# A software pipeline over five engines: another cyclic order of all parts, and the ones of the key rows filled once and copied

## The diff under test

The parts of all engines are put in another order, and some move over the end of the loop body into the next iteration: the transposes of the context from one group behind to two, one third of the scores and the fourth of the transposed scores, the first half of the values, the fourth gate-up product, and on VectorE some quantising steps. RING follows. The statistics of the layer norm are taken in the iteration of the aggregation, ahead of it. The quantising passes over the weights in iterations 2 and 3 stand after the aggregation; before, they stood ahead of it. The loads of the score operands move from the end of an iteration to the start of the next. The ones of the key rows were filled by VectorE for all three buffers; now GpSimd fills buffer 0, and two transfers, issued on the queue behind the weight loads, copy it to buffers 1 and 2; TensorE waits for these copies where it waited for the fill.

```diff
         RING = [(9, o_ready, 1, 1),
-                (5, attn_ready, 2, 1),
-                (2, qf_ready, 4, 4),
+                (2, cT_lo, 1, 1),
+                (7, gu_act, 8, 6),
                 (7, gu_read, 4, 4),
                 (8, hqT_lo, 4, 1),
+                (2, qf_ready, 4, 4),
+                (5, attn_ready, 2, 1),
                 (2, kf_ready, 4, 4),
                 (5, attn_ready, 2, 2),
+                (8, hqT_lo, 4, 2),
                 (6, xqT_lo, 1, 1),
-                (8, hqT_lo, 4, 2),
+                (5, aT_lo, 1, 1),
                 (2, v_ready, 1, 1),
-                (5, aT_lo, 1, 1),
                 (8, hqT_lo, 4, 4),
                 (6, gu_read, 4, 1),
+                (5, x1_ready, 1, 1),
                 (6, gu_act, 8, 2),
-                (5, x1_ready, 1, 1),
                 (6, gu_read, 4, 2),
-                (1, cT_lo, 1, 1),
-                (6, gu_read, 4, 3),
                 (1, xnT_lo, 1, 1),
-                (6, gu_act, 8, 6)]
-        DN, OT0, QP, GU5, HT0, KP, OT1, XQT, HT1, VP, AT, HT2, GU0, GU1, OP, GU2, CT, GU3, XNT, GU4 = range(20)
+                (6, gu_read, 4, 3)]
+        DN, CT, GU4, GU5, HT0, QP, OT0, KP, OT1, HT1, XQT, AT, VP, HT2, GU0, OP, GU1, GU2, XNT, GU3 = range(20)
...
+            sp.wait_ge(setup_fill, 2)
+            ones = slice(SCORE_ROWS, SCORE_ROWS + MAX_ROWS)
+            for e in range(1, OPS_BUFS):
+                sp.dma_start(ks[ones, e], ks[ones, 0]).then_inc(ones_copied, 16)
...
+                if (g := group(it, 3)) is not None:
+                    load_ops(g)
...
-                if (g := group(it, 2)) is not None:
-                    load_ops(g)
...
+            nc.gpsimd.memset(ks[SCORE_ROWS:SCORE_ROWS + MAX_ROWS, 0], 1.0).then_inc(setup_fill, 1)
+            pool.wait_ge(setup_fill, 2)
...
-            nc.vector.memset(ks[SCORE_ROWS:SCORE_ROWS + MAX_ROWS], 1.0).then_inc(ones_ready, 1)
...
+                if (g := group(it, 4)) is not None:
+                    row_max(g, 1)
+                if (g := group(it, 8)) is not None:
+                    quantise_h(g, 5)
+                if (g := group(it, 7)) is not None:
+                    gate_C(g, 0)
+                if (g := group(it, 1)) is not None:
+                    statistics_x(g)
+                if (g := group(it, 8)) is not None:
+                    quantise_h(g, 6)
                 if (g := group(it, 7)) is not None:
                     gate_A(g, 1)
+                if (g := group(it, 8)) is not None:
+                    quantise_h(g, 7)
                 if (g := group(it, 2)) is not None:
                     low_part(xnT, XNT, xnT_hi, xnT_lo, g)
+                if (g := group(it, 8)) is not None:
+                    quantise_h(g, 8)
+                if (g := group(it, 6)) is not None:
+                    quantise_x(g, 0)
+                if (g := group(it, 2)) is not None:
+                    low_part(cT, CT, cT_hi, cT_lo, g)
+                if (g := group(it, 9)) is not None:
+                    result(g)
+                if (g := group(it, 8)) is not None:
+                    quantise_h(g, 9)
+                if (g := group(it, 6)) is not None:
+                    quantise_x(g, 2)
+                if (g := group(it, 4)) is not None:
+                    row_max(g, 2)
+                if (g := group(it, 6)) is not None:
+                    quantise_x(g, 3)
+                if (g := group(it, 6)) is not None:
+                    quantise_x(g, 4)
+                if (g := group(it, 7)) is not None:
+                    gate_C(g, 1)
+                if (g := group(it, 6)) is not None:
+                    quantise_x(g, 5)
+                if (g := group(it, 8)) is not None:
+                    hidden_low(g, 0)
+                if (g := group(it, 1)) is not None:
+                    aggregate(stats, mv, ln1, ln1_scale, g)
+                if (g := group(it, 6)) is not None:
+                    quantise_x(g, 6)
                 if it == 2:
                     quantise_weights(0)
                 if it == 3:
                     quantise_weights(1)
-                if (g := group(it, 8)) is not None:
-                    quantise_h(g, 8)
-                if (g := group(it, 8)) is not None:
-                    quantise_h(g, 9)
-                if (g := group(it, 6)) is not None:
-                    quantise_x(g, 0)
-                if (g := group(it, 1)) is not None:
-                    aggregate(stats, mv, ln1, ln1_scale, g)
-                if (g := group(it, 4)) is not None:
-                    row_max(g, 2)
...
-                if (g := group(it, 0)) is not None:
-                    statistics_x(g)
...
-            pe.wait_ge(setup_fill, 2)
-            pe.wait_ge(ones_ready, 1)
+            pe.wait_ge(setup_fill, 3)
+            pe.wait_ge(ones_copied, 16 * (OPS_BUFS - 1))
...
-                if (g := group(it, 5)) is not None:
-                    heads_T(g, 0, it)
+                    values(g, 0)
+                if (g := group(it, 5)) is not None:
+                    scores_T(g, 4)
+                if (g := group(it, 2)) is not None:
+                    context_T(g, it)
                 if (g := group(it, 9)) is not None:
                     down(g, 1, it)
                 if (g := group(it, 5)) is not None:
+                    scores_T(g, 5)
+                if (g := group(it, 7)) is not None:
+                    gate_up(g, 4, it)
+                if (g := group(it, 5)) is not None:
                     scores_T(g, 6)
                 if (g := group(it, 4)) is not None:
+                    scores(g, 2)
+                if (g := group(it, 4)) is not None:
                     max_T(g, 0)
+                if (g := group(it, 7)) is not None:
+                    gate_up(g, 5, it)
+                if (g := group(it, 5)) is not None:
+                    scores_T(g, 7)
+                if (g := group(it, 8)) is not None:
+                    hidden_T(g, 0, it)
...
                 if (g := group(it, 1)) is not None:
-                    context_T(g, it)
+                    xn_T(g, it)
                 if (g := group(it, 6)) is not None:
                     gate_up(g, 3, it)
-                if (g := group(it, 4)) is not None:
-                    values(g, 0)
-                if (g := group(it, 3)) is not None:
-                    scores(g, 2)
-                if (g := group(it, 4)) is not None:
-                    scores_T(g, 4)
-                if (g := group(it, 1)) is not None:
-                    xn_T(g, it)
-                if (g := group(it, 6)) is not None:
-                    gate_up(g, 4, it)
...
```

More of the change, by code:

```diff
@@ L144, in flamingo_block @@
         setup_fill = sem("setup_fill")
-        ones_ready = sem("ones_ready")
+        ones_copied = sem("ones_copied")
         setup_act = sem("setup_act")
@@ L399, in _ @@
                     load_x(g)
+                if (g := group(it, 3)) is not None:
+                    load_ops(g)
                 if (g := group(it, 9)) is not None:
                     store(g)
+                if (g := group(it, 5)) is not None:
+                    load_residual(g)
                 if (g := group(it, 2)) is not None:
                     send_q(g, 0)
-                if (g := group(it, 5)) is not None:
-                    load_residual(g)
                 if (g := group(it, 2)) is not None:
@@ L508, in _ @@
             for it in range(ITERS):
+                if (g := group(it, 6)) is not None:
+                    scale_of_squares(g, squares2, var_e2, neg2, rstd2, shift2, ln2, ln2_scale, xn2_ready)
+                if (g := group(it, 7)) is not None:
+                    product_C(g, 0)
                 if (g := group(it, 4)) is not None:
@@ L514, in _ @@
                     product_A(g, 1)
+                if (g := group(it, 7)) is not None:
+                    product_C(g, 1)
                 if (g := group(it, 1)) is not None:
                     scale_and_shift(g, ln1, ln1_scale, mv, var_e, neg, rstd, shift, xn_ready)
-                if (g := group(it, 7)) is not None:
-                    product_C(g, 1)
                 if (g := group(it, 2)) is not None:
@@ L537, in _ @@
                 if (g := group(it, 6)) is not None:
-                    product_C(g, 0)
-                if (g := group(it, 5)) is not None:
-                    scale_of_squares(g, squares2, var_e2, neg2, rstd2, shift2, ln2, ln2_scale, xn2_ready)
+                    product_A(g, 0)
         @block.scalar
@@ L652, in _ @@
                 if (g := group(it, 6)) is not None:
+                    squares(g, x1[:, g % X1_BUFS], xn2, squares2, neg2, ln2, ln2_scale)
+                if (g := group(it, 7)) is not None:
+                    gate_up_C(g, 0)
+                if (g := group(it, 7)) is not None:
+                    gate_A(g, 1)
+                if (g := group(it, 2)) is not None:
+                    high(xnT[0][:], XNT, xnT_ps, g + 1, q_ps, g, xnT_hi)
+                if (g := group(it, 5)) is not None:
```

(84 more changed lines are left out.)

21 lines of the change are left out of this document (removed).

## The computation

```python
def attention(query, key, value):
    Q = query @ W_q.T + b_q; K = key @ W_k.T + b_k; V = value @ W_v.T + b_v   # 16 heads of 16
    weights = softmax(Q K^T / sqrt(16))
    return (weights @ V) @ W_o.T + b_o

def fp4_quant_dequant(x):                       # blocks of 16 along the last dim
    scale = max(max|xb| / 6, 1e-12)
    return GRID[searchsorted(MID, |xb / scale|)] * sign(xb) * scale

def fp4_linear(x, w):
    return fp4_quant_dequant(x) @ fp4_quant_dequant(w).T

def ffn(x):
    return fp4_linear(silu(fp4_linear(x, w_gate)) * fp4_linear(x, w_up), w_down)

x = x + tanh(g_xattn[0]) * attention(layernorm(x), ctx, ctx)
x = x + tanh(g_ffn[0]) * ffn(layernorm(x))
```

## The kernel as it stood

| | |
|---|---|
| time, median of 3 | 1901.46 us (1899.79 to 1905.72) |
| profiled execution, time / span | 1899.06 us / 1897.2 us |
| TensorE matmul busy | 1812.6 us, 96% |
| VectorE busy | 1750.0 us, 92% |
| ScalarE busy | 1370.1 us, 72% |
| GpSimd busy | 1289.7 us, 68% |
| chain that ended last | TensorE 91%, VectorE 5%, ScalarE 2% |
| mean granted TensorE clock | 0.984 |

### Its profile

How to read it: one execution, slowest core, us unless ns; L and a number is a source line. 1 busy time by engine, 2 the same in 40 slices (tenths; PEclk the granted TensorE clock), 3 DMA queues, 4 the chain that set the end, 5 groups by cost and what they waited for, 6 DMA issues and landing times.

```text
span 1897.2 us, 50313 instructions
## 1 busy us (share of the span) xinstructions
PE 1812.6 (96%) x18232; PEld 1636.2 (86%) x18232; DVE 1750.0 (92%) x2863; ACT 1370.1 (72%) x3349; POOL 1289.7 (68%) x1740
## 2 busy tenths in 40 slices
PE   4589999999999999999999999999999999999986
PEld 3478998999999899999999999989999998999875
DVE  6659999999999999999999999999999999999996
ACT  3378778777777877777787777778777777877652
POOL 2347777777777777777777777777777777776641
PEclk8799999999999999999999999999999999999998
DMA  4755665565566556556655665665565566555300
GB/s 131 146 117 119 131 132 124 120 135 124 115 132 134 122 120 136 125 114 131 132 124 119 131 129 114 132 134 122 120 135 124 115 131 132 124 119 119 65 25 17
DMA packets 206470, 226.32 MB, mean 119 GB/s; under 512 B 27280, under 2 KB 193680, under 8 KB 193936
## 3 DMA queue, kind: packets, MB, share of 16 engines
q1 hardware_dynamic: 199696, 221.53, 55.1%
q10 hardware_dynamic: 6528, 1.57, 0.4%
HBM read 154.34 MB, written 67.11 MB: 117 GB/s over the span
## 4 chain that ended last, share of the span: by engine, by line
PE 91%; DVE 5%; ACT 2%; issue 1%; POOL 1%; ACTq 0%; POOLq 0%; DVEq 0%
PE ring L953 56%; PE pv_bank L1045 7%; PE s_bank L1057 6%; PE st_bank L1029 6%; PE ring L984 6%; PE ring L1077 5%; PE ring L1012 3%; PE ring L1002 2%; DVE ks L775 1%; DVE mneg L826 0%; PE pv_bank L1019 0%; DVE h L745 0%; DVE qh_v L748 0%; DVE qh_amax L739 0%; ACT pr L643 0%
## 5 line engine op out<-in xcount | busy, mean ns | idle before, releaser
L953 PE MATMUL ring<-wguT,xqT 128*128 128x512 f32 (+1 forms) x2304 | 582.4, 388 | 1.9 <-DVE uy L810 1.8
L643 ACT ACTIVATE pr<-st_bank 128x512 f32<-128x512 f32 x512 | 310.7, 607 | 219.7 <-PE st_bank L1029 211.2
L953 PEld LDWEIGHTS ring<-wguT,xqT 128*128 128x128 f32 x2304 | 399.6, 189 | 50.7 <-DVE uy L810 2.7
L826 DVE TENSOR_REDUCE mneg<-s_bank 128x8 f32<-128x1024 f32 x256 | 309.6, 1209 | 60.4 <-PE s_bank L1057 60.4
L493 POOL TENSOR_TENSOR h<-uy 128x512 f32<-128x512 f32 x128 | 247.7, 1935 | 43.6 <-DVE uy L805 37.2
L953 PE MATMUL ring<-wdT,hqT 128*128 128x256 f32 x1920 | 253.5, 284 | 0.0
L953 PEld LDWEIGHTS ring<-wdT,hqT 128*128 128x128 f32 x1920 | 241.6, 191 | 0.0
L497 POOL TENSOR_TENSOR h<-uy 128x192 f32<-128x192 f32 x128 | 114.1, 891 | 164.3 <-DVE uy L810 164.3
L1029 PE MATMUL st_bank<-qs,ks 99*128 99x128 bf16 x2048 | 201.4, 220 | 7.4 <-ACT pr L643 6.6
L1057 PE MATMUL s_bank<-ks,qs 96*128 96x128 bf16 x2048 | 159.6, 221 | 12.8 <-DVE mneg L826 11.5
L1057 PEld LDWEIGHTS s_bank<-ks,qs 96*128 96x128 bf16 x2048 | 124.4, 98 | 36.9 <-issue 22.1
(11 more groups left out here) (148 smaller groups left out, 4589.4 us busy)
## 6 DMA issues: line engine op xcount, KB each, us to landing
ks<-k_scr SPq DMA_DIRECT2D x384, 128.0 KB, 7.4
q_scr<-qparts SPq DMA_DIRECT2D x384, 64.0 KB
k_scr<-kparts SPq DMA_DIRECT2D x384, 64.0 KB
qs<-q_scr SPq DMA_DIRECT2D x64, 384.0 KB, 5.2
x_in<-in_x_dram SPq DMA_DIRECT2D x64, 256.0 KB, 8.7
c_in<-in_ctx_dram SPq DMA_DIRECT2D x64, 256.0 KB, 3.3
qs<-q_scr SPq DMA_DIRECT2D x64, 256.0 KB, 5.8
x<-in_x_dram SPq DMA_DIRECT2D x64, 256.0 KB, 2.7
```

The lines of the kernel that those rows point to most:

```text
L643: nc.scalar.activation(pr[:, n % PR_BUFS], st_bank[:].rearrange("p (h t) -> p h t", h=4), ACT.Exp).then_inc(p_ready, 1)
L826: dve.tensor_reduce(mneg[:, b, 8 * (i % 2):8 * (i % 2) + 8], s_bank[:].rearrange("p j (h t) -> p (j h) t", t=SEQ), AX.X, ALU.max, negate=T ...
L953: ins = pe.matmul(dst, lhs[a][k], rhs[b][k], start=(first and k == 0 and i == 0), stop=(k == n - 1 and i == 2))
```

## Timing with the edit

Change in run time: +0.7%.

The changed kernel takes 1913.88 us (median of 6 runs, 1912.6 to 1917.4), beside 1900.62 us for the kernel before in the same session: a ratio of 1.007, 95% interval 1.006 to 1.008. It is 13.3 us slower. The profiled execution took 1914.11 us, with a span of 1912.3 us.

A forecast was written before the change was run, and what follows sets the result against it. TensorE, busy throughout from 250 to 1700 us, was taken to bound the kernel, leaving only start and end to change. Terms +5.7 - 6 came to about 0, with -1.5 for the reordered mix: predicted 1900 us, range 1889 to 1911.

The forecast's parts named there:

- late copies of the ones +5.7: Start: copies issued behind the weight loads hold TensorE's first bias product from 16.6 to about 22.3 us, +5.7 us.
- weight passes behind the aggregations -6: Group 1's aggregation ahead of the 9.7 us pass: pass and other engines' steps run side by side, saving 5 to 7 us.
- -1.5 for the new order: End of the kernel, where each group's chain is serial: the reordered mix was taken as -1.5 us.
- about 2 had been expected: Start: without VectorE's 10.30 us fill of the key rows, the first bias product could start about 2 us sooner.
- No new gap in the middle: From 250 to 1700 us TensorE is busy throughout; the change was expected to keep that, as no engine gets more work.
- The loss of 0.15 us in each round: Rival, 64 rounds: gaps since VectorE has 5% to spare, +10 us, 1911 us; slower by over 0.3% had chance 0.22.
- a guess of 2 us either way at the end: End of the kernel: each group's serial chain may move the time 2 us either way.

## Review

### Why the prediction was wrong

The forecast was no change, 1900 us with 1889 to 1911, as the sum of three terms: late copies of the ones +5.7, weight passes behind the aggregations -6, and -1.5 for the new order. Measured were 1913.9 us beside 1900.6.

**The main cause is two parts of about the same size.** The copies of the ones, placed on the queue behind 2.1 MB of weight loads, cost about 8 us: added alone to the kernel before they made it 1909.3 us beside 1901.2, and taken out of the changed kernel they gave back 7.8 us (1906.1 instead of 1913.9). The new order of the parts costs about 8 us too (interval 5.5 to 10.6): with VectorE's fill and the passes' old place restored, so that the order alone was left, the kernel took 1909.4 us beside 1901.2. The passes behind the aggregations give 4.6 us back (1896.6 us when that was done alone). The three sum to 11.7 of the 13.3 us; the rest is within the spread of the runs.

**The copies wait for the weight loads and everything waits for the copies: right, but too small.** The bias product, TensorE's first product after the setup transposes, was put at 22.3 us; it started at 23.10 in the changed kernel, and at 24.49 with the copies alone. It starts 1.1 and 2.0 us after the last weight load has landed, not 0.3, and the term is +8, not +5.7. The delay of the product, 6.5 us in the changed kernel, is not all of it: with VectorE's fill put back the first store came 7.5 us earlier, and why it gains 1 us on the way is open. That it is the place and not the copying was shown by issuing the same two copies ahead of the loads: the product started at 14.92 us, 1.7 sooner than with VectorE's fill (about 2 had been expected), and the kernel took 1903.0 us, 10.9 less.

**The quantising pass over the weights and the steps of the other engines side by side: right in kind, a little too large.** The term was -5 to -7, the measured one -4.6, with an interval of 2.7 to 6.3. With the pass behind it, the aggregation of the layer norm of group 1 came 9.7 us earlier, but VectorE's split of the transposed result, which stands behind the pass, only 3.3 us: the pass now runs at the same time as GpSimd's subtractions, its steps of 0.53 and 0.89 us take 1.38 and 1.73 us in the changed kernel, and the whole pass 13.3 us instead of 9.8.

**No new gap in the middle: right.** From 250 to 1700 us TensorE is busy for 1450.00 us of 1450.00 after as before. The busy time does not show everything, however: by the stores of group 0 and group 55 a round takes 27.70 instead of 27.67 us, 2.0 us over 55 rounds. The loss of 0.15 us in each round, the named way to a slower kernel of 1911 us, did not happen; that its time was near is an accident.

**The order gives 1.5 us: this is the step that failed.** It was put at -1.5 us without a row behind it, from a guess of 2 us either way at the end, and its effect on the fill was put at nothing; alone it costs 8.2 us. The saturated middle was rightly read as leaving only start and end, but the order also sets how the pipeline fills and drains.

Filling: the loads of the score operands were moved from the end of an iteration to behind the next load of x, and that load waits for a late transpose. So they were issued at 94.68 instead of 83.81 us, right ahead of the 12 KB transfer with the row maxima of the scores, and TensorE waited for those until 108.7. With these loads alone put back the changed kernel took 1909.45 us, 4.4 less, its first store came 4.6 us earlier, and TensorE no longer waited for the row maxima (8.5 us in all before that). The two kernels were level at 91.9 us and 4.0 us apart at 117.65 and 113.66, so of these waits the one until 108.7 is what cost the time.

Draining and rounds: the five profiled kernels with the new order took 1523.67 to 1523.70 us for the 55 rounds and 128.14 to 128.19 us from the store of group 55 to that of group 60; the three with the old order took 1521.67 us and 124.82 to 124.86. So these 2.0 and 3.3 us belong to the order, whatever else was changed. What makes them stays open.

From the store of group 60 to the end, the profiled pair differs by 3.4 us (54.1 and 50.6), but most of that goes with the granted clock, a mix of the levels of 1.2 and 2.4 GHz. The kernels with the old order took 50.6, 52.1 and 53.1 us there at clocks of 0.86, 0.80 and 0.77; those with the new order took 53.3 to 53.7 us at 0.77, and 53.9 and 54.1 at 0.75. At the same clock of 0.77 the order thus costs 0.2 to 0.6 us. In the changed kernel 15 products of the down weights take 3.40 us from 1887.63 on, and 15 such products take 1.96 us from 1906.91 on. What is left to see of the order there, kernel after first and before second, is in the last group's pass on VectorE and the transposes behind it:

```profile
1892.27 0.89 DVE L764 TENSOR_TENSOR qh_v<-qh_v,qh_c 128x1408 bf16<-128x1408 bf16 x1
1894.09 0.75 DVE L860 SCALAR_TENSOR_TENSOR x<-ring,tf,x 128x512 f32<-128x512 f32 x1 [0.93 <-PE ring L960]
1894.76 1.62 DVE L766 TENSOR_TENSOR h<-qh_v,qh_s 128x1408 f32<-128x1408 bf16 x1
...
1896.43 1.86 PE L1084 MATMUL ring<-ident,h 128*128 128x128 f32 x8 [2.38 <-DVE h L766]
```

```profile
1879.49 0.89 DVE L756 TENSOR_TENSOR qh_v<-qh_v,qh_c 128x1408 bf16<-128x1408 bf16 x1
1880.41 1.63 DVE L758 TENSOR_TENSOR h<-qh_v,qh_s 128x1408 f32<-128x1408 bf16 x1
1881.96 0.75 DVE L853 SCALAR_TENSOR_TENSOR x<-ring,tf,x 128x512 f32<-128x512 f32 x1
...
1882.85 0.63 PE L1077 MATMUL ring<-ident,h 128*128 128x128 f32 x4 [2.16 <-DVE x L853]
```

After, the last step of the pass stands behind the result of the group before (L860), which waits for TensorE's down product; before, it stood ahead of it, and the transposes came behind the result. From the end of the first step shown to the transposes it is 3.3 us instead of 2.5. Gate-up product 4 (counted from 0) also moved from ahead of the down products to behind them. These two are read from the trace and were not tried by themselves.

### What to carry to other kernels

A transfer that is waited for early has to be issued ahead of the large ones: two copies of 24 KB behind the weight loads cost 8 us, and issued ahead of them they were not waited for at all. The Trainium skill, DMA: Bandwidth & Descriptors, section "Issuing engines are not separate DMA queues", says that transfers started by different engines run on the same 16 DMA engines and interleave. By that, another queue is no way around, and the row maxima agree: ScalarE issued them on its own queue, and behind the 1.5 MB of operand loads of the other queue they were waited for until 8.8 us after their issue; with those loads moved away TensorE did not wait for them.

When the middle of a pipelined loop is saturated, a new cyclic order changes little there (here 0.04 us in a round of 27.7) and can win or lose mostly in the fill and the drain. Read both ends separately, by the stores of the first and the last groups, and look in each engine's list for a part that has come to stand behind one with a later wait. Compare the last stretch at equal granted clocks, or leave it out.

### What was not expected of the hardware

VectorE steps over 16-bit tiles of 128x1408 went from 0.53 to 1.38 us and from 0.89 to 1.73 us beside GpSimd's work on 128x512 tiles, so passes of 9.8 us took 13.3 and 12.3 us.

Busy time and mean clock mislead here. Of the 15.1 us that the span of the profiled execution grew, 10.7 lie in TensorE's busy time with the same 18232 matmuls, and its mean clock was 0.971 instead of 0.984. But other executions of the same changed kernel, at 0.979 to 0.981, took 1912.6 to 1913.6 us, and executions of the kernel before with clocks of 0.976 to 0.981 took 1899.5 to 1902.5: some 12 us of the loss stand at an equal clock. Nor does a late start go with a low clock: up to the first store it was 0.89 in the changed kernel with the operand loads put back, whose bias product started at 24.42 us, and 0.82 in the one with the copies issued first, where it started at 14.92.
